# Scan layer of a four-stage network: loops over four chunks in place of two, and the transposes of du ahead of the silu of u

## The edit

The loops of all engines over the chunks hold four chunks in their bodies, and what is left over (two chunks for the compute engines, none more for the DMA issuing engine) is written out. `DU[1]`, the two groups of transposes of du for the second half, moves from steps 9 and 10 to steps 7 and 8. The group numbers of the last convolution block and of the first du group are swapped for that. The scaling that reads the transposed du of the first half for the last time (step 11's) moves from step 8 to step 7. The silu of u stays at step 9 of ScalarE (`SILU_AT`).

```diff
-    HS, CONV, DU, YT = (19, 20, 25, 26), (2, 3, 5, 7), ((0, 1), (8, 9)), (17, 18, 4, 6)
+    HS, CONV, DU, YT = (19, 20, 25, 26), (2, 3, 5, 8), ((0, 1), (7, 9)), (17, 18, 4, 6)
...
-                                  (CONV[2], (5, 2)), (YT[3], (6, 1)), (CONV[3], (7, 2)), (DU[1][0], (9, 1)), (DU[1][1], (10, 1)),
+                                  (CONV[2], (5, 2)), (YT[3], (6, 1)), (DU[1][0], (7, 1)), (CONV[3], (7, 2)), (DU[1][1], (8, 1)),
...
-    SCALE_AT = {7: 4, 11: 8, 17: 14, 28: 25}
+    SCALE_AT = {7: 4, 11: 7, 17: 14, 28: 25}
...
             body(0, 0, 0, True, False)
-            with eng.Fori(0, (NC - 2) // 2) as i:
-                body(i * 2 + 1, 1, i, False, False)
-                body(i * 2 + 2, 0, i + 1, False, False)
+            with eng.Fori(0, (NC - 2) // 4) as i:
+                body(i * 4 + 1, 1, i * 2, False, False)
+                body(i * 4 + 2, 0, i * 2 + 1, False, False)
+                body(i * 4 + 3, 1, i * 2 + 1, False, False)
+                body(i * 4 + 4, 0, i * 2 + 2, False, False)
+            for c in range((NC - 2) // 4 * 4 + 1, NC - 1):
+                body(c, c % 2, c // 2, False, False)
             body(NC - 1, 1, NC // 2 - 1, False, True)
...
-            with sp.Fori(0, (NC - 4) // 2) as i:
-                body(i * 2 + 1, 1, False, False, True)
-                body(i * 2 + 2, 0, False, False, True)
+            with sp.Fori(0, (NC - 4) // 4) as i:
+                for j in range(4):
+                    body(i * 4 + (j + 1), (j + 1) % 2, False, False, True)
```

## The program it belongs to

```python
def mamba_mixer(x, W_in, conv_w, conv_b, W_x, W_dt, b_dt, A_log, Dp, W_out):
    proj = x @ W_in.T
    hs, gate = jnp.split(proj, 2, axis=-1)
    hs_c = jax.lax.conv_general_dilated(hs.transpose(0, 2, 1), conv_w, (1,), [(D_CONV - 1, 0)], ...
    hs = jax.nn.silu(hs_c.transpose(0, 2, 1) + conv_b)
    ssm_in = hs @ W_x.T
    dt_r, Bm, Cm = jnp.split(ssm_in, [R, R + N], axis=-1)
    dt = jax.nn.softplus(dt_r @ W_dt.T + b_dt)
    A = -jnp.exp(A_log)
    def step(state, inp):
        dt_t, B_t, C_t, u_t = inp
        dA = jnp.exp(dt_t[:, :, None] * A)
        state = dA * state + dt_t[:, :, None] * B_t[:, None, :] * u_t[:, :, None]
        y = jnp.einsum('bin,bn->bi', state, C_t)
        return (state, y)
    _, ys = jax.lax.scan(step, state0, xs)
    y = (ys.transpose(1, 0, 2) + hs * Dp) * jax.nn.silu(gate)
    return y @ W_out.T
```

## Where the time went without the edit

| | before |
|---|---|
| time, median of 3 | 9124.59 us (9121.99 to 9151.29) |
| the profiled execution's own time | 9138.68 us |
| its span in the trace | 9136.9 us |
| granted TensorE clock, mean | 0.961 |
| busy share: PE, DVE, ACT, POOL | 89%, 80%, 67%, 72% |
| DVE busy in the stretch 4400 to 6400 us | 1959.86 of 2000 us |
| POOL busy in the same stretch | 1914.06 of 2000 us |
| PE busy in the same stretch | 1754.25 of 2000 us |
| instructions executed | 154193 |
| instruction queues q8 and q14 | 5.87 MB and 3.56 MB |

### One profiled run, no edit

One profiled execution on the slowest core, in us unless ns is written; L12 is line 12 of the kernel. 1 busy time (PEld: TensorE's weight loads), 2 busy tenths in 40 slices (PEclk: granted clock), 3 DMA queues, 4 the chain that ended last, 5 costly groups with the idle time before them and its releaser, 6 DMA issues. The chain is left out here.

```text
span 9136.9 us, 154193 instructions
## 1 busy us (share of the span) xinstructions
PE 8111.4 (89%) x42338; PEld 5678.4 (62%) x42338; DVE 7277.9 (80%) x8330; ACT 6100.1 (67%) x10979; POOL 6586.2 (72%) x3188
## 2 busy tenths in 40 slices
PE   9999999887888888888888888888888888888889
PEld 2775577554666566666666666666666666666678
DVE  7003400227999999999999999999999999999986
ACT  1222122337878888788888888878888888888763
POOL 0000000007999999999999999999999999999962
PEclk9999999998999999999999999999999999999999
DMA  0000000343444434434444443443444444444352
GB/s 27 10 18 28 5 14 11 116 132 96 125 123 123 122 122 127 122 123 123 123 128 123 122 124 121 127 123 121 124 125 125 122 122 121 125 126 123 122 172 80
DMA packets 592368, 951.81 MB, mean 104 GB/s; under 512 B 58371, under 2 KB 243687, under 8 KB 582359
## 3 DMA queue, kind: packets, MB, share of 16 engines
q1 hardware_dynamic: 582359, 875.27, 30.2%
q0 software_dynamic: 9216, 67.11, 3.8%
HBM read 778.58 MB, written 96.47 MB: 96 GB/s over the span
## 5 line engine op out<-in xcount | busy, mean ns | idle before, releaser
L1468 POOL TENSOR_TENSOR mm_hc<-mm_h,mm_c 128x1024 f32<-128x1024 f32 x2048 | 4831.7, 2382 | 276.3 <-DVE mm_h L1416 259.7
L1416 DVE TENSOR_TENSOR_SCAN mm_h<-mm_da,mm_carry,mm_p_q 128x512 f32<-128x512 f32 x3072 | 3750.6, 1270 | 0.0
L1118 PEld LDWEIGHTS mm_p_y<-mm_ident,mm_hc 128*128 128x128 f32 x16384 | 1979.2, 145 | 458.3 <-issue 343.3
L1118 PE MATMUL mm_p_y<-mm_ident,mm_hc 128*128 128x128 f32 x16384 | 2210.9, 280 | 3.9 <-POOL mm_hc L1468 3.9
L1282 ACT ACTIVATE mm_da<-mm_dt,mm_a 128x512 f32<-128x512 f32 x3072 | 2045.1, 716 | 12.6 <-DMA mm_dt<-mm_sp_e 7.1
L1394 DVE TENSOR_TENSOR mm_p_q<-mm_du,mm_p_q 128x512 f32<-128x512 f32 x2560 | 1634.1, 687 | 166.3 <-POOL mm_du L1452 100.2
L1406 DVE TENSOR_TENSOR_SCAN mm_h<-mm_p_q,mm_carry,mm_bu 128x512 f32<-128x512 f32 x1024 | 1250.6, 1267 | 0.0
L1459 POOL TENSOR_TENSOR mm_bu<-mm_du,mm_b 128x1024 f32<-128x1024 f32 x512 | 1210.6, 2364 | 11.7 <-DMA mm_b<-bc 9.6
L1078 PE MATMUL mm_p_w<-mm_hs,mm_taps 128*128 128x512 f32 x2048 | 1015.2, 620 | 107.9 <-ACT mm_du_t L1213 105.4
L234 PE MATMUL at_p_all<-at_v,at_probs 128*128 128x257 f32 x4096 | 931.3, 381 | 11.9 <-DVEq L305 11.9
L354 POOL COPY at_qnow<-at_qa 128x512 bf16 x16 | 9.7, 609 | 1256.1 <-PE at_p_all L220 658.6
(11 more groups left out here) (255 smaller groups left out, 10892.9 us busy)
## 6 DMA issues: line engine op xcount, KB each, us to landing
mm_c<-bc SPq DMA_DIRECT2D x2048, 256.0 KB, 3.3
mm_b<-bc SPq DMA_DIRECT2D x512, 256.0 KB, 3.5
mm_dt<-mm_sp_e POOLq DMA_DIRECT2D x64, 1024.0 KB, 8.6
mm_xn<-xn SPq DMA_DIRECT2D x65, 512.0 KB, 5.1
xn<-fc_xn SPq DMA_DIRECT2D x256, 128.0 KB, 2.1
mix<-mm_out SPq DMA_DIRECT2D x128, 256.0 KB, 3.5
co_xo<-mix SPq DMA_DIRECT2D x128, 256.0 KB, 2.9
at_xT<-in_xT SPq DMA_DIRECT2D x4, 2048.0 KB, 10.5
```

The lines of the kernel that those rows point to most:

```text
L1118: mm = nc.tensor.matmul(y_block(tb, j), hc[:, k % HB, j, tb * P:(tb + 1) * P], ident_sb[:, :], is_transpose=True, start=False, stop=(k % N ...
L1416: nc.vector.tensor_tensor_scan(h[:, k % 4, j, :], da[:, k % 4, j, :], p_q[:, slot(p, k, j), :], carry[:, p, k, j:j + 1], ALU.mult, ALU.add ...
L1468: nc.gpsimd.tensor_tensor(hc[:, k % HB, :, :], h[:, k % 4, :, :], c_sb[:, k % CRING:k % CRING + 1, :].broadcast_to([P, 2, T]), ALU.mult).t ...
```

## Forecast, written ahead of the run

VectorE was taken to bound the scan layer, busy for 1959.86 of 2000 us. 19 us won, 9 lost and 3 won made about 13 us gained, so 9111 us, range 9078 to 9136.

## Measured

The kernel needs nearly the same time, 0.44% less.

The kernel after takes 9093.34 us (median of 7 runs, 9087.53 to 9102.71), beside 9134.0 us for the kernel before in the same comparison (7 runs, 9112.88 to 9151.29). The ratio is 0.9956, with a 95% interval of 0.9944 to 0.9969: faster by 0.44%, some 41 us. The profiled execution of the kernel after took 9088.27 us, its span is 9086.5 us, and its mean granted clock 0.964. The two profiled executions lie 50 us apart (9138.68 and 9088.27 us), some 9 us more than the medians, so what their traces add up to is read against 50 us.

What follows compares the result with a forecast made beforehand.

Steps and rivals of the forecast that it cites:

- the second term: At chunk starts of the scan layer: more gate waits at VectorE give back 9 us of the gain.
- The turns: At the loop turns of the scan layer: 16 fewer, 1.2 us of VectorE each, win 19 us.
- The gate waits: At chunk starts without a turn: VectorE loses about 1.1 us each, 16 more such starts, about half of 18 us counted.
- The du transposes: At steps 10 and 11: transposes ahead of the silu shorten TensorE's waits, but VectorE isn't waiting there; 3 us gained.
- The way to the other side: Every chunk start without a turn at half clock: 2.54 us, 46 times, 117 us replacing 75; about 9160 us; slower 0.07.

## Afterwards

### Why the prediction was right in its direction and range, and where a step missed

Three words first. A turn is the jump at the end of a loop's body back to its start. A gate wait is VectorE's wait, a few steps into a new chunk, for TensorE to finish y, which the gate product reads. A late half clock is a stretch at half of TensorE's clock (granted 0.5, which is 1.2 GHz in place of 2.4) that lasts into the matmuls just ahead of that product.

The forecast was 9111 us, with a range from 9078 to 9136 us, as a sum of three terms: 19 us won by 16 turns fewer, 9 us lost again by more gate waits, 3 us won by the earlier du transposes. Measured were 9093.34 us beside 9134.0 us, 41 us faster. The time lies in the range, but the gain is three times the 13 us that the sum gave, because the second term had the wrong sign. It came out faster by over 0.3%, to which the forecast gave a chance of 0.30 beside 0.63 for less; that the range held owes something to its width.

**The main cause of the gain** is that VectorE, which is busy for 98% of the scan layer, waits less at the chunk starts. The loops of four chunks do it alone: with them and the du groups left at their old steps the kernel took 9094.26 us. From 2400 to 8550 us of the two traces, whose executions lie 50 us apart, VectorE's waits fall by 48 us. Some 30 us of that are gate waits (39.3 to 9.1 us), and 18 us are turns (about 35 to 17 us). Of the 41 us between the medians the gate waits are thus about 23 us, an estimate: 41 less the 18 of the turns.

**The turns: right.** The price of a turn was put at 1.2 us for VectorE, although TensorE stands some 4 us and ScalarE 3.4 us at theirs. In two kernels without gate waits, the one with 14 turns (and early du transposes) waits 17.9 us less for turns than the one with 30, and took 9074.16 us in place of 9093.67 us: 1.1 to 1.2 us for each of 16 turns. With TensorE alone turning each second chunk, VectorE's waits at turns didn't grow. The time was 8 us above the changed kernel's, a difference of which the runs leave the size unsure, and in the one trace of it, the slowest run of ten, the gate waits were 35.6 us in place of 9.1. So the price at VectorE's own turn is shown; that TensorE's longer stand costs nothing more is not.

**The gate waits: wrong.** The step said that a chunk start without a turn costs 1.1 us on average, because TensorE stands there and then runs at half clock, that 16 turns become such starts, and that half of this comes back. The mechanism is right: in eight traces with 480 chunk starts, all 113 starts with a late half clock (into the last 2.7 us before the gate product was due) had a gate wait, and only one of the other 367. The mistake was to take an average over the starts as the price of one start. TensorE stands at every such start. Whether VectorE pays depends on where the half clock falls: with the convolution begun 3.4 us ahead of the gate product, it cost 2.54 us where the half clock lay over the convolution (four matmuls in 3.78 us), and nothing where it lay over the y adds ahead of it (four matmuls in 1.98 us). A hint of it was there ahead: in the trace of before only 21 of 60 chunks have such a wait, of 0.2 to 2.5 us. With loops of four chunks 5 of 60 have one.

How the spacing of the turns chooses those starts can be followed in the traces, though no run isolates it. From one chunk start to the next without a turn, the half clock comes about 0.25 us later against the gate product; over a turn it comes 0.9 to 1.1 us earlier (medians of the traces, over starts without a gate wait). With a turn at each second chunk that adds up to some 0.7 us earlier per two chunks, with one at each fourth to some 0.35 us per four chunks. So in the changed kernel the half clock moves about four times more slowly against the chunks. Its trace has spells of 16 to 19 chunks in a row without a gate wait, the kernel before has none longer than 7. That the slower movement is what makes them long fits these numbers, but a run that changes it alone is missing.

The order of the turns among the engines matters too. With VectorE's turns alone put back to each second chunk, the gate waits rose from 9.1 to 49.8 us and the kernel took 9162.48 us, 69 us more; only about 19 us of that is the price of 16 turns. VectorE is then late by its turn while TensorE isn't, and TensorE stands 4.01 us for the copies and starts the convolution partly at half clock (0.68 on average from 4501.5 to 4505 us).

A second change shows the gate waits' price from the other side. When ScalarE copied the transposed du ahead of two decays that wait for VectorE, with all 30 turns left, one start of 60 had a late half clock, the gate waits fell from 39.3 to 0.2 us, and the time from 9135.45 to 9093.67 us.

**The du transposes: nearly right.** They were given 3 us. Moved alone, the kernel took 9131.92 us beside 9135.45 us, a ratio of 0.9993 with an interval from 0.9981 to 1.0004, which holds no difference. They do cut TensorE's waits for the copies, from 188.6 to 88.5 us, but TensorE then waits 92.2 us for the silu of u, at steps where VectorE never waited.

**The way to the other side** was named as the half clock at every start without a turn, 9160 us. Its sum was short: 46 such waits of 2.54 us make 117 us, but the 14 turns that stay cost some 17 us more, so by its own terms it came to about 9180 us. The changed kernel went the other way. The condition is real all the same: with VectorE turning alone, 31 gate waits in place of 5 and 9162 us.

The Trainium skill, TensorE: Matmul & The Clock Gate, section HAM oscillation, describes a kernel whose matmuls start at the low clock behind each of TensorE's waits for a DMA. The trace agrees on the direction where the granted clock was 0.50 from 5637 to 5642 us, behind a stand of 2.95 us for a copy; in the changed kernel the convolution behind a stand of 1.28 us ran at 0.99.

### What to carry to other kernels

Where one engine is nearly full, ask of each wait not what it costs on average but what must coincide for it to be paid; a wait that comes and goes from one round of a loop to the next is a near miss, and a change of the rhythm can take it away or multiply it. It is better to remove the coincidence than to move it: letting a copy go ahead of work that waits for the bottleneck, so that TensorE no longer stood for it just ahead of what VectorE needed, won as much as the change did, and both together gave 9074 us. A loop's turn should be priced first at the engine that is the bottleneck (1.1 to 1.2 us here), not at the one that stands longest (4.2 us). And engines that hand work to each other should turn at the same chunk: here VectorE's extra turns alone cost 69 us.

### What the runs showed of the hardware that was not expected

- The gate waits seem to make most of the scatter too. The kernel before ran from 9111.82 to 9160.16 us in 23 runs; with the gate waits gone and nothing else changed in the loops, 6 runs lay between 9092.19 and 9095.49 us, and with loops of four as well, 6 runs between 9071.89 and 9074.88 us.
- One engine turning alone can cost more than all turning together: VectorE's turns at each second chunk, with the others at each fourth, gave 9162.48 us, more than the 9135.45 us of the kernel in which all turn at each second chunk.
- Longer loop bodies cost nothing that shows: with four chunks in them ScalarE stood 14 times at its turns, 49.4 us in all, and with two 30 times, 108.5 us, which is 3.5 and 3.6 us each. At the turns shown TensorE stood 3.95 us, beside 4.19.
- The half clock harms only where it covers the last matmuls ahead of VectorE's next input. In the changed kernel 56 of 60 chunk starts had a stretch at granted clock 0.5, and at only 5 of them did VectorE wait for y.
